# Four cross-attention layers on eight cores: query weights times keys formed ahead in place of query projections, the inputs and layer 0's first work rearranged, and key tables of one layer at a time

## The chip, the cores and the metric

The kernel runs on all eight cores of one Trainium2 chip, on two dies of four cores. Every core takes two of the sixteen sequences and runs the same program on them; the cores don't talk to each other. The metric is the device time of the slowest core in microseconds (us). Engines are called TensorE (PE, its weight loads PEld), VectorE (DVE), ScalarE (ACT), GpSimd (POOL) and SyncE (SP, which issues the loads). A core computes from SBUF and PSUM; TensorE writes into PSUM only.

## The reference

Four layers of cross-attention are run one after the other on x (16 sequences of 256 tokens, 256 wide), all over the same context (16 x 77 keys, 512 wide). Layer 0 has 16 heads of 16 over 4 groups of keys, with an rmsnorm ahead. Layers 1 to 3 are these, with 16 heads of 64 and each its own weights:

```python
def layer(x, ctx, mask_A, mask_B, Wq, Wk, Wv, Wo, bo, tok_A, tok_B):
    q, k, v = x @ Wq, ctx @ Wk, ctx @ Wv              # 256 x 1024, 512 x 1024, 512 x 1024
    q, k, v = [a.reshape(B, -1, 16, 64).transpose(0, 2, 1, 3) for a in (q, k, v)]
    logits = einsum('bhqd,bhkd->bhqk', q, k) * 64 ** -0.5
    col_bias[:, tok_A] = -20 * (1 - mask_A)[:, None]  # the same for every head and sequence
    col_bias[:, tok_B] = -20 * (1 - mask_B)[:, None]
    probs = softmax(logits + col_bias)
    return (probs @ v).transpose(0, 2, 1, 3).reshape(B, 256, 1024) @ Wo + bo + x
```

## The kernel before

x lies transposed: channels over the partitions in two chunks (`CT` = 2), the 512 tokens of the core's two sequences along the free dimension. Scores and probabilities have 128 tokens over the partitions and 8 heads x 77 keys along the free dimension. A layer has `STEPS` = 8 steps `k`, one for each of sequence `b` (2), half of the heads `m` (2) and token tile `q` (2). In the texts below a step is counted by these numbers, 0 to 7.

What a step of layers 1 to 3 does, by engine. `score` puts a step's scores into two PSUM banks: first a product of `penalty` and `key_is`, which puts the masks' penalty on the named keys, then a product of queries and keys for each head. `shift` (VectorE) takes the row maximum (`top`) and subtracts it (`ex`), `exponents` (ScalarE) takes the exponential, `totals` (VectorE) the row sum (`total`) and its reciprocal (`recip`), `normalise` (GpSimd) the probabilities. Two steps later `turn` transposes them on TensorE (and `rest` the keys past the 64th of two steps), and ScalarE and VectorE split them into two parts `pT_hi` and `pT_lo`. Such a pair of fp32r values, high part and what it leaves, stands for one fp32 value: a product is made of three fp32r products (high by high, high by low, low by high). `attend` multiplies the turned probabilities with `u`, which is values times `Wo`, formed ahead, into `out_ps`; `result` adds to x, and `x_parts` splits the new x into `x_hi` (ScalarE) and `x_lo` (GpSimd).

Besides there is work of its own pace, in jobs: `k` and `v` make keys and values of a couple of head pairs (four of each in a layer), `q` the queries of a sequence and a couple (eight in a layer, each 12 fp32r products of the split weights `wq_hi`, `wq_lo` with the split x), `u` and `u_rest` the products of values and `Wo`. Every job writes into one bank of `work` in PSUM, which has three (`WORK = 3`), in turn. `begin` waits until the job three places earlier has been emptied:

```python
def emptied(step):
    if step in SECOND:
        pe.wait_ge(lo_done, SECOND[step] + 1)   # VectorE has taken its part
    else:
        pe.wait_ge(hi_done, JOB[step] + 1)      # ScalarE has
```

For `u` and `turn` ScalarE first copies the whole bank (the high part) and VectorE then subtracts it (the low part). For `k`, `v` and `q` each of the two takes half of the bank. VectorE waits for ScalarE's part (`hi_done`) before its own in every case.

The order of everything is one list, `ORDER`, made by `program_order` from the hand-written tables `fill(l, k)` and `last_steps`. Every engine walks this list and does its own part of each entry in that order, so a copy of a job stands behind the exponential and the row sum of the step if the job is in the second half of the pair (`before_norm`, `after_norm`) that `fill` gives. Jobs of the next layer (its keys, its first values, its first queries) lie in the steps of the layer before. Layer 0 is done in the same list with its own jobs (`q0`, `k0`, `v0`, `turn0`, `pv0`, `project0`), and holds the first keys, values and queries of layer 1. Weights are loaded by SyncE: `wkv` in four chunks a layer through two buffers, `wq` and `wo` whole.

Of the kernel before, what the change touches and what calls it, by code (L numbers as in the profile page):

```python
# [27 lines left out]
P = 128  # L28
# [38 lines left out]
def program_order():  # L67
# [15 lines left out]
    def q(l, b, *couples):  # L83
        return [(l, "q", (b, i)) for i in couples]

    def fill(l, k):

        if l == LAYERS:
            return [], []
        if l == 0:  # L90
            return [
                ([], some(0, "q0", 1) + some(0, "v0", 0)),
                ([], some(1, "k", 0)),
                ([], some(1, "k", 1)),
                ([], some(1, "k", 2) + some(1, "wq", 0)),
                ([], some(1, "k", 3) + some(1, "wq", 1)),
                ([], some(1, "v", 0)),
                ([], some(1, "v", 1)),
                (some(1, "v", 2), q(1, 0, 0, 1) + some(1, "v", 3)),
            ][k]  # L100
        if l == LAYERS - 1:
            return [
                ([], u(l - 1, 1, 1) + q(l, 0, 2, 3)),
                (some(l, "v", 1), some(l, "v", 2)),
                ([], u(l, 0, 0)),
                (some(l, "v", 3), q(l, 1, 0, 1) + some(l, "u_rest", 0)),
                ([], u(l, 0, 1)),
            ][k]
        n = l + 1
        return [  # L110
            ([], q(l, 0, 2, 3)) if l == 1 else ([], u(l - 1, 1, 1) + q(l, 0, 2, 3)),
            ([], some(l, "u_rest", 0)) if l == 1 else (some(l, "v", 1), some(l, "v", 2, 3)),
            ([], u(l, 0, 0)) if l == 1 else ([], u(l, 0, 0) + some(l, "u_rest", 0)),
            (some(n, "k", 0), some(n, "k", 1) + q(l, 1, 0, 1)) if l == 1 else (some(n, "k", 0), q(l, 1, 0, 1)),
            ([], u(l, 0, 1) + q(l, 1, 2, 3) + some(n, "wq", 0)),
            (some(n, "k", 2), some(n, "wq", 1)) if l == 1 else (some(n, "k", 1), some(n, "k", 2) + some(n, "wq", 1)),
            ([], u(l, 1, 0) + some(l, "u_rest", 1)),
            (some(n, "k", 3), q(n, 0, 0, 1) + some(n, "v", 0)),
# [37 lines left out]
def last_steps(l):  # L156
# [5 lines left out]
    def u(m):  # L162
# [3 lines left out]
        step("scores", 5) + step("q", (1, 2), (1, 3)) + step("turn", 3) + step("rest", 1) + step("exp", 5)  # L166
        + step("norm", 5)
# [8 lines left out]
JOBS = ("q0", "k0", "v0", "turn0", "pv0", "q", "k", "v", "u", "u_rest", "turn", "rest")  # L176
# [11 lines left out]
def build(nc, keys_in, queries_in, values_in, wkv, wq, wo, masks, tokens, out_dram):  # L188
    with ExitStack() as ctx:
# [10 lines left out]
        q0_words = sb("q0_words", [P, CT * C + CT * TOK + CT])  # L200
        wq0_sb = q0_words[:, 0:CT * C].rearrange("p (c n) -> p c n", c=CT)
        x = q0_words[:, CT * C:CT * (C + TOK)].rearrange("p (c t) -> p c t", c=CT)
        nw_sb = q0_words[:, CT * (C + TOK):]
# [5 lines left out]
        wq_sb = sb("wq_sb", [P, CT, PAIRS * P])  # L209
        wq_hi = sb("wq_hi", [P, CT, PAIRS * P], F32R)  # L210
        wq_lo = sb("wq_lo", [P, CT, PAIRS * P], F32R)
# [8 lines left out]
        kt = [sb(f"kt{n}", [P, PAIRS, KEYS]) for n in range(2)]  # L220
        vt = sb("vt", [P, PAIRS, KEYS])
        vr = sb("vr", [P, PAIRS, CB, SLOT])
        q_sb = sb("q_sb", [P, PAIRS, TOK])

        q_words = q_sb[:].rearrange("p j t -> p (j t)")
        k0d = q_words[:, 0:2 * CB * BFLAT].rearrange("p (m b n) -> p m b n", m=2, b=CB)
        q0_sb = q_words[:, 2 * CB * BFLAT:2 * CB * BFLAT + 2 * TOK].rearrange("p (m t) -> p m t", m=2)
        k0_sb = o0[:, 0, 0:2 * SK].rearrange("p (m n) -> p m n", m=2)
        v0_pad = sb("v0_pad", [P, CB, KVH0, PAD])
        u_hi = sb("u_hi", [P, CB, 2 * HT, C], F32R)  # L230
        u_lo = sb("u_lo", [P, CB, 2 * HT, C], F32R)
# [9 lines left out]
        with ExitStack() as first_layer:  # L241
            pT0 = [first_layer.enter_context(nc.sbuf_tensor(f"pT0_{n}", [P, 2 * HT, SQ], F32)) for n in range(2)]
        pT_hi, pT_lo = [], []
        for n in range(2):
            pT_hi.append(sb(f"pT_hi{n}", [P, HT, SQ], F32R))
            pT_lo.append(sb(f"pT_lo{n}", [P, HT, SQ], F32R))

# [16 lines left out]
        row_at = sb("row_at", [P, 3, 4])  # L264
        row_kind = sb("row_kind", [P, 3])
        is_token = sb("is_token", [P, LAYERS - 1, 4, SK])
        is_either = sb("is_either", [P, LAYERS - 1, 2, SK])
# [10 lines left out]
        q0_in = sem("q0_in")  # L278
# [23 lines left out]
        wq_hi_done = sem("wq_hi_done")  # L302
        wq_lo_done = sem("wq_lo_done")

        squared = sem("squared")
        summed = sem("summed")
# [40 lines left out]
        def parts(l, kind, i, pT, u, xp):  # L347
# [5 lines left out]
            if kind == "u_rest":  # L353
                return u[:, i, HP::HT, :], pair_of(bank(step))
            if kind == "turn":
# [11 lines left out]
        def _(sp):  # L367
# [9 lines left out]
            sp.dma_start(q0_words[:], queries_in).then_inc(q0_in, 16)  # L377
            sp.dma_start(v0_words[:], values_in).then_inc(v0_in, 16)
            for l in range(1, LAYERS):

                for n in range(2):
                    load_chunk(l, n)
                if l > 1:
                    sp.wait_ge(wq_lo_done, CT * (l - 1))
                sp.dma_start(wq_sb[:], wq[l - 1]).then_inc(wq_in, 16)
                load_chunk(l, 2)
# [12 lines left out]
        def _(pe):  # L399
# [7 lines left out]
            def emptied(step):  # L407

                if step in SECOND:
# [4 lines left out]
            def q0_job(m):  # L414
                out = begin((0, "q0", m))
                pe.wait_ge(wq0_scaled, 1)
                for c in range(CT):
# [668 lines left out]
```

## Time and profile before

| | |
|---|---|
| time, median of 3 runs (lowest to highest) | 252.22 us (251.69 to 252.72) |
| the profiled execution's own time | 253.28 us |
| its span on the slowest core, core 2 | 251.5 us |
| spans of the eight cores | 248.1 to 251.5 us |
| TensorE busy, weight loads | 233.6 us (93%), 202.2 us (80%) |
| VectorE, ScalarE, GpSimd busy | 155.9 us (62%), 96.6 us (38%), 74.8 us (30%) |
| loaded by a core | 20.51 MB, 84 GB/s over the span |

The profile is of one execution, with times from the first instruction of the slowest core. The time of an execution is its span and what lies around it. A busy share is that of the whole span; what a stage is limited by is read from the stretch itself. An fp32 product shows as two records in the trace, an fp32r product as one. Matmuls overlap in the array, so their spacing is what counts, not the mean length of a record.

### The profile page before, as it was taken

The page shows a single profiled execution, that of the slowest core. Times are in us where ns is not written, and L with a number is a line of the kernel's source. Part 1 is how long each engine was busy: PE and PEld are TensorE (multiplying, and loading weights), DVE is VectorE, ACT ScalarE, POOL GpSimd, SP SyncE. Part 2 cuts the span into 40 slices and gives each one's busy share as a digit, 9 for nine tenths or more (in the row PEclk, how much of TensorE's full clock was granted, in tenths as well). Part 3 has the DMA queues.
Part 4 walks back from the last instruction along what each step waited for, and adds up shares of the span by engine and source line. Part 5 has one row for each costly group of instructions (what it writes and reads, how often), then busy time and mean ns, then how long its engine had stood idle before and what let it go on. Part 6 is the DMA issues. An engine that isn't in the chain of part 4 may idle for free.

```text
span 251.5 us, 5207 instructions; the slowest of 8 cores (248.1 to 251.5 us)
## 1 busy us (share of the span) xinstructions
PE 233.6 (93%) x2152; PEld 202.2 (80%) x2152; DVE 155.9 (62%) x300; ACT 96.6 (38%) x212; POOL 74.8 (30%) x124
## 2 busy tenths in 40 slices
PE   1999996999989999999999999999999999999795
PEld 0568773979858889879899698896998978887694
DVE  0159899463578456785566575466754758668861
ACT  2324653243445324453232432544333324325430
POOL 5223364121224223642202231354312132222220
PEclk9999998599999999999999999999999999999999
DMA  6980417032600400004037600040224000000101
GB/s 157 301 304 3 167 53 285 16 154 65 272 0 3 167 3 0 3 0 169 5 163 233 270 3 0 3 167 3 89 82 167 3 0 0 3 0 4 42 3 42
DMA packets 3655, 21.37 MB, mean 85 GB/s; under 512 B 424, under 2 KB 944, under 8 KB 1328
## 3 DMA queue, kind: packets, MB, share of 16 engines
q1 hardware_dynamic: 3600, 21.03, 24.0%
q8 instruction: 17, 0.28, 0.4%
q14 instruction: 6, 0.05, 0.1%
q10 hardware_dynamic: 32, 0.01, 0.0%
HBM read 20.51 MB, written 0.52 MB: 84 GB/s over the span
## 4 chain that ended last, share of the span: by engine, by line
PE 77%; DVE 14%; ACT 3%; DMA 2%; issue 1%; POOL 1%; DVEq 0%; ACTq 0%
PE out_ps L596 18%; PE work L450 17%; PE work L463 14%; PE scores L536 8%; PE work L479 5%; PE work L548 3%; PE scores L532 3%; DVE ex L809 3%; DVE total L816 3%; DVE top L804 2%; DMA k_words<-keys_in 2%; PE work L428 2%; DVE u_lo L786 2%; PE work L555 1%; PE work L576 1%
## 5 line engine op out<-in xcount | busy, mean ns | idle before, releaser
L942 POOL TENSOR_TENSOR probs<-ex,recip 128x512 f32<-128x512 f32 x24 | 25.4, 1060 | 111.6 <-DVE recip L818 111.6
L450 PE MATMUL work<-k_words,wkv_sb 128*128 128x154 f32 x384 | 57.2, 305 | 0.3 <-DVE kt L780 0.3
L450 PEld LDWEIGHTS work<-k_words,wkv_sb 128*128 128x128 f32 x384 | 53.1, 195 | 3.2 <-issue 1.2
L596 PE MATMUL out_ps<-pT_hi,u_hi 128*128 128x256 f32 x120 | 35.2, 294 | 0.0
L816 DVE TENSOR_REDUCE total<-ex 128x8 f32<-128x616 f32 x32 | 25.4, 794 | 14.0 <-ACT ex L715 11.7
L596 PE MATMUL out_ps<-pT_lo,u_hi 128*128 128x256 f32 x120 | 33.9, 283 | 0.0
L596 PE MATMUL out_ps<-pT_hi,u_lo 128*128 128x256 f32 x120 | 33.9, 282 | 0.0
L786 DVE TENSOR_TENSOR u_lo<-work,u_hi 128x512 fp32r<-128x512 f32 x30 | 19.3, 680 | 15.8 <-ACT u_hi L684 15.8
L463 PE MATMUL work<-x_hi,wq_hi 128*128 128x256 f32 x96 | 28.5, 297 | 0.6 <-ACT vr L676 0.6
L715 ACT ACTIVATE ex<-ex 128x616 f32<-128x616 f32 x24 | 17.2, 718 | 29.2 <-DVE ex L809 29.1
L804 DVE TENSOR_REDUCE top<-scores 128x8 f32<-128x616 f32 x32 | 25.3, 789 | 4.0 <-PE scores L536 3.4
L809 DVE TENSOR_TENSOR ex<-scores,top 128x616 f32<-128x616 f32 x32 | 25.6, 800 | 3.1
L463 PE MATMUL work<-x_hi,wq_lo 128*128 128x256 f32 x96 | 27.1, 282 | 0.0
L463 PE MATMUL work<-x_lo,wq_hi 128*128 128x256 f32 x96 | 27.1, 282 | 0.0
L536 PE MATMUL scores<-kt,q_sb 64*128 64x77 f32 x384 | 24.3, 266 | 0.0
L596 PEld LDWEIGHTS out_ps<-pT_hi,u_hi 128*128 128x128 f32 x120 | 22.9, 191 | 1.5 <-issue 0.8
L684 ACT CAST u_hi<-work 128x512 fp32r<-128x512 f32 x30 | 16.2, 587 | 20.4 <-PE work L479 19.7
L536 PEld LDWEIGHTS scores<-kt,q_sb 64*128 64x128 f32 x384 | 24.0, 187 | 0.0
L786 DVE TENSOR_TENSOR pT_lo<-work,pT_hi 128x512 fp32r<-128x512 f32 (+1 forms) x36 | 20.4, 595 | 5.9 <-ACT pT_hi L684 5.8
L596 PEld LDWEIGHTS out_ps<-pT_lo,u_hi 128*128 128x128 f32 x120 | 22.9, 191 | 0.0
L596 PEld LDWEIGHTS out_ps<-pT_hi,u_lo 128*128 128x128 f32 x120 | 22.9, 191 | 0.0
L684 ACT CAST pT_hi<-work 128x512 fp32r<-128x512 f32 (+1 forms) x36 | 17.5, 518 | 7.9 <-PE work L548 7.0
(97 smaller groups left out, 336.7 us busy)
## 6 DMA issues: line engine op xcount, KB each, us to landing
wkv_sb<-wkv SPq DMA_DIRECT2D x12, 1024.0 KB, 5.5
wq_sb<-wq SPq DMA_DIRECT2D x3, 1024.0 KB, 8.6
wo_sb<-wo SPq DMA_DIRECT2D x3, 1024.0 KB, 4.9
q_words<-queries_in SPq DMA_DIRECT2D x1, 769.0 KB, 7.5
out<-q_words SPq DMA_DIRECT2D x4, 128.0 KB, 1.8
k_words<-keys_in SPq DMA_DIRECT2D x1, 436.0 KB, 4.8
v_words<-values_in SPq DMA_DIRECT2D x1, 387.0 KB, 8.5
mrow<-masks ACTq DMA_DIRECT2D x2, 4.0 KB
```

Of the source, the lines that this page charges most:

```text
L450: last = nc.tensor.matmul(out[:, j * KEYS:(j + 1) * KEYS], wkv_sb[n % 2][:, e, at:at + P], ctx_sb[:, e, :], start=(e == 0), stop=(e == ET ...
L463: last = nc.tensor.matmul(out[:, t * SQ:(t + 1) * SQ], wp[:, c, j * P:(j + 1) * P], xp[:, c, tokens_of(b)], start=(c == 0 and n == 0), sto ...
L479: last = nc.tensor.matmul(out[swapped][at:at + MAIN, i * C:(i + 1) * C], vt[rows, j, b * SK:b * SK + MAIN], wo_sb[rows, j, :], start=True, ...
L536: last = nc.tensor.matmul(out[s][:, t * SK:(t + 1) * SK], q_sb[rows, m * HP + t, ts], kt[l % 2][rows, m * HP + t, b * SK:(b + 1) * SK], st ...
L596: last = nc.tensor.matmul(out_ps[:, c, :], up[:, b, m * HT + t, cs], pp[s % 2][:, t, :], start=(m == 0 and c == 0 and t == 0 and i == 0), ...
L684: nc.scalar.copy(dst, src).then_inc(hi_done, 1)
L715: nc.scalar.activation(e, e, ACT.Exp).then_inc(exped, 1)
L786: nc.vector.tensor_tensor(dst, src, hi.bitcast(F32), ALU.subtract).then_inc(lo_done, 1)
L804: nc.vector.tensor_reduce(t, s, AX.X, ALU.max).then_inc(maxed, 1)
L809: nc.vector.tensor_tensor(ex[n % 3][:].rearrange("p (a h n) -> p a h n", a=2, n=SK), s, t.unsqueeze(3).to_broadcast((P, 2, HH // 2, SK)), ...
L816: nc.vector.tensor_reduce(total[n % 2][:], heads(ex[n % 3][:]), AX.X, ALU.add).then_inc(totalled, 1)
L942: nc.gpsimd.tensor_tensor(main, e[:, :, :, 0:MAIN], r.unsqueeze(3).to_broadcast((P, HP, 2, MAIN)), ALU.mult)
```

## The change

Queries are no longer made. A layer's scores are x times (Wq times keys): for every head the product g of its query weights (rows of `wq`, now loaded transposed) and its scaled keys, 256 channels x 77 keys, is made ahead (`g_jobs`) and split into `g_hi` and `g_lo`. A job `g` is of a couple `i`, a chunk of channels `c` and a half `s` of the rows; the two halves are filled by one call, into two banks. There are 16 such jobs (8 calls) in a layer. Scores are then made of 12 products of 128 rows by 308 columns (x split by g split) in place of 8 of 64 rows by 77 columns, and the penalty's two products have 128 rows. The split of `wq` goes. `fill` is written anew, with `v` jobs 1 to 3 of layer 1 moved from layer 0 into layer 1.

The rest: the load of layer 0's query weights and of x are two now, in that order; VectorE spreads `k0` ahead of ScalarE's copy; VectorE adds the squares of x's two chunks, and TensorE sums one chunk instead of two; scores of layer 0 wait for less. The tables of suppressed keys (`is_token`, `is_either`, `key_is`) were made for three layers at once in steps 4 to 6 of layer 0; they are made for the next layer in steps 4 and 5 of each. Keys `kt` have one buffer instead of two. `k0d` and `q0_sb` have places of their own.

```diff
     def fill(l, k):
...
         n = l + 1
         return [
-            ([], q(l, 0, 2, 3)) if l == 1 else ([], u(l - 1, 1, 1) + q(l, 0, 2, 3)),
-            ([], some(l, "u_rest", 0)) if l == 1 else (some(l, "v", 1), some(l, "v", 2, 3)),
...
+            ([], g(l, 2)) if l == 1 else ([], u(l - 1, 1, 1) + g(l, 2)),
+            (some(l, "v", 1), g(l, 3) + some(l, "v", 2)),
...
+            (some(n, "k", 1), g(n, 0) + some(n, "k", 2)),
...
+            (some(n, "k", 3), g(n, 1) + some(n, "v", 0)),
         ][k]
...
-            def q_job(l, b, i):
-                out = begin((l, "q", (b, i)))
-
-                pe.wait_ge(wq_lo_done, CT * l)
-                pe.wait_ge(x_lo_done, (l - 1) * CB + b + 1)
+            def g_jobs(l, i, c):
+
+                out = [begin((l, "g", (i, c, s))) for s in range(2)]
+                pe.wait_ge(lo_done, SECOND[l, "k", i] + 1)
+                if i == 0 and c == 0:
+                    pe.wait_ge(wq_in, 16 * l)
                 for t in range(2):
                     j = 2 * i + t
...
+                    for s in range(2):
+                        rows = slice(s * HD, (s + 1) * HD)
+                        last = nc.tensor.matmul(out[s][:, t * KEYS:(t + 1) * KEYS], wq_sb[rows, j, c * P:(c + 1) * P],
+                                                kt[rows, j, :], start=True, stop=True)
+                        if t == 1:
+                            last.then_inc(filled, 1)
...
-                    for t in range(HP):
-                        for s, rows in enumerate(halves):
-                            last = nc.tensor.matmul(out[s][:, t * SK:(t + 1) * SK], q_sb[rows, m * HP + t, ts],
-                                                    kt[l % 2][rows, m * HP + t, b * SK:(b + 1) * SK],
-                                                    start=False, stop=(t == HP - 1))
+                    for c in range(CT):
+                        for n, (xp, gp) in enumerate(((x_hi, g_hi), (x_hi, g_lo), (x_lo, g_hi))):
+                            for s in range(2):
+                                last = nc.tensor.matmul(out[s], xp[:, c, ts],
+                                                        gp[:, c, b, m, s].rearrange("p t n -> p (t n)"),
+                                                        start=False, stop=(c == CT - 1 and n == 2))
...
             def hi_part(l, kind, i):
-                dst, src = parts(l, kind, i, pT_hi, u_hi, x_hi)
+
+                if kind == "g" and l > 1 and i[0] % 2 == 0 and i[1:] == (0, 0):
+                    m = i[0] // 2
+                    act.wait_ge(scored, l * STEPS - (1 - m) * QT)
+                dst, src = parts(l, kind, i, pT_hi, u_hi, g_hi)
                 nc.scalar.copy(dst, src).then_inc(hi_done, 1)
...
             def lo_part(l, kind, i):
-                dst, src = parts(l, kind, i, pT_lo, u_lo, x_lo)
-                hi, _ = parts(l, kind, i, pT_hi, u_hi, x_hi)
+                dst, src = parts(l, kind, i, pT_lo, u_lo, g_lo)
+                hi, _ = parts(l, kind, i, pT_hi, u_hi, g_hi)
                 nc.vector.tensor_tensor(dst, src, hi.bitcast(F32), ALU.subtract).then_inc(lo_done, 1)
...
+            def squares():
+                dve.wait_ge(squared, 1)
+                nc.vector.tensor_tensor(ex[0][:, 0:TOK], ex[0][:, 0:TOK], ex[1][:, 0:TOK],
+                                        ALU.add).then_inc(squares_added, 1)
...
-                    elif l == 0 and i == 4:
-                        keys_named()
-                    elif l == 0 and i == 5:
-                        keys_named_by_pair()
-                    elif l == 0 and i == 6:
-                        keys_suppressed()
+                    elif l + 1 < LAYERS and i == 4:
+                        keys_named(l + 1)
+                    elif l + 1 < LAYERS and i == 5:
+                        keys_suppressed(l + 1)
```

How the program stands at two places, row by row (line, operation, output and inputs, shape of the output; xN is N in a row). First TensorE in step 5 of layer 2, from the scores of step 5 to those of step 6, before:

```order
L532 MATMUL scores<-key_is,penalty 128x308 x2
L536 MATMUL scores<-kt,q_sb 128x77 x8
L450 MATMUL work<-k_words,wkv_sb 128x154 x16
L548 MATMUL work<-ident,probs 128x128 x4
L532 MATMUL scores<-key_is,penalty 128x308 x2
L536 MATMUL scores<-kt,q_sb 128x77 x8
```

And after the change, the same step (L542 and L537 are scores, L452 keys, L466 the g products of one couple in two calls, L554 turned probabilities):

```order
L542 MATMUL scores<-g_lo,x_hi 128x308 x2
L542 MATMUL scores<-g_hi,x_lo 128x308 x2
L452 MATMUL work<-k_words,wkv_sb 128x154 x8
L466 MATMUL work<-kt,wq_sb 128x154 x8
L452 MATMUL work<-k_words,wkv_sb 128x154 x8
L554 MATMUL work<-ident,probs 128x128 x4
L537 MATMUL scores<-key_is,penalty 128x308 x2
L542 MATMUL scores<-g_hi,x_hi 128x308 x2
```

Of two key jobs in a row one stays in its place, and a couple's g stands between them. Each call of it takes the next two of the three banks.

Second VectorE in the same step, before:

```order
L804 TENSOR_REDUCE top<-scores 128x8
L809 TENSOR_TENSOR ex<-scores,top 128x616
L780 TENSOR_SCALAR kt<-work 128x154
L816 TENSOR_REDUCE total<-ex 128x8
L818 RECIPROCAL recip<-total 128x8
L780 TENSOR_SCALAR kt<-work 128x154
L786 TENSOR_TENSOR pT_lo<-work,pT_hi 128x4x128
L804 TENSOR_REDUCE top<-scores 128x8
```

And after the change:

```order
L798 TENSOR_REDUCE top<-scores 128x8
L803 TENSOR_TENSOR ex<-scores,top 128x616
L875 TENSOR_TENSOR key_is<-is_either 128x308
L779 TENSOR_SCALAR kt<-work 128x154
L810 TENSOR_REDUCE total<-ex 128x8
L812 RECIPROCAL recip<-total 128x8
L785 TENSOR_TENSOR g_lo<-work,g_hi 128x2x2x77 x4
L779 TENSOR_SCALAR kt<-work 128x154
L785 TENSOR_TENSOR pT_lo<-work,pT_hi 128x4x128
L798 TENSOR_REDUCE top<-scores 128x8
```

The four `g_lo` stand behind the row sum and its reciprocal, where the second key job's half stood; a third of `key_is` is new in this step.

## Rows read from the trace of the kernel before

**Rows 1.** Stretches of core 2: length, busy us (instructions) of each engine, granted clock, DMA.
```profile
62.30:119.30 57.00, 54.59 (x545) 47.71 (x544) 37.02 (x69) 23.83 (x49) 19.49 (x28) 1.00 0.19 72
119.30:186.00 66.70, 65.42 (x625) 59.16 (x625) 41.48 (x83) 25.25 (x58) 19.49 (x28) 1.00 0.26 96
186.00:236.40 50.40, 49.32 (x495) 43.62 (x494) 34.73 (x67) 18.64 (x42) 11.97 (x22) 1.00 0.06 22
```

**Rows 2.** Chain of waits in layer 2: start us, length us, what.
```profile
129.01 6.50 PE work L450 x48
...
157.72 3.10 PE work L463 x24
...
162.67 4.40 PE work L450 x32
...
167.50 0.34 PE scores L532 x2
167.84 0.85 PE scores L536 x16
168.69 3.78 PE out_ps L596 x30
...
182.29 2.10 PE work L450 x16
```

**Rows 3.** Chain of waits again: a job u and what follows it.
```profile
172.47 1.03 PE work L479 x16
...
174.15 0.70 DVE u_lo L786
...
174.89 0.66 PE work L548 x4
```

**Rows 4.** Chain of waits in layer 0.
```profile
12.66 1.69 PE scores L503 x16
...
32.14 2.80 DVE is_token L867
...
37.79 2.32 DVE is_either L874
```

**Rows 5.** Timeline: two of eleven query products: start, length, engine, operation.
```profile
148.17 0.28 PE L463 MATMUL work<-x_lo,wq_hi 128*128 128x256 f32 x1
...
149.37 0.28 PE L463 MATMUL work<-x_hi,wq_lo 128*128 128x256 f32 x1
```

**Rows 6.** Groups of copies and subtractions: busy us, mean ns of one, idle before.
```profile
L786 DVE TENSOR_TENSOR u_lo<-work,u_hi 128x512 fp32r<-128x512 f32 x30 | 19.3, 680 | 15.8 <-ACT u_hi L684 15.8
...
L684 ACT CAST u_hi<-work 128x512 fp32r<-128x512 f32 x30 | 16.2, 587 | 20.4 <-PE work L479 19.7 <-PE work L493 0.7
...
L796 DVE COPY q_sb<-work 128x256 f32<-128x256 f32 x26 | 10.8, 415 | 14.8 <-ACT q_sb L695 13.0 <-ACT q_sb L692 1.3
...
L695 ACT COPY q_sb<-work 128x256 f32<-128x256 f32 x24 | 9.0, 374 | 21.2 <-PE work L463 21.0
```

**Rows 7.** Timeline: a step whose first job makes keys.
```profile
145.49 2.37 PE L450 MATMUL work<-k_words,wkv_sb 128*128 128x154 f32 x16
...
148.83 0.80 DVE L816 TENSOR_REDUCE total<-ex 128x8 f32<-128x616 f32 x1 [0.29 <-ACT ex L715]
...
149.66 0.20 DVE L818 RECIPROCAL recip<-total 128x8 f32<-128x8 f32 x1
```

**Rows 8.** Mean granted clock of three cores, with their spans.
```profile
core 1: 250.5 us, clock 0.985
core 2: 251.5 us, clock 0.984
...
core 4: 248.6 us, clock 0.991
```

**Rows 9.** Core 2 where TensorE stands longest in layer 0: a window.
```profile
44.00:48.00 4.00, 4.00 (x19) 3.89 (x16) 1.96 (x3) 1.08 (x2) 1.22 (x1) 0.50 0.00 0
```

**Rows 10.** The same place in the timeline.
```profile
42.25 1.94 PE L576 MATMUL work<-pT,v_pad 77*32 77x256 f32 x16 [1.90 <-DVE vr L776]
```

More of the change, by code:

```diff
@@ L165, in last_steps @@
     return (
-        step("scores", 5) + step("q", (1, 2), (1, 3)) + step("turn", 3) + step("rest", 1) + step("exp", 5)
-        + step("norm", 5)
+        step("scores", 5) + [(l, "u", (0, 1, swapped)) for swapped in range(2)] + step("turn", 3) + step("rest", 1)
+        + step("exp", 5) + step("norm", 5)
         + step("scores", 6) + step("turn", 4) + step("attend", (1, 0)) + step("exp", 6) + step("norm", 6)
@@ L175 @@
 ORDER = program_order()
-JOBS = ("q0", "k0", "v0", "turn0", "pv0", "q", "k", "v", "u", "u_rest", "turn", "rest")
+JOBS = ("q0", "k0", "v0", "turn0", "pv0", "k", "v", "g", "u", "u_rest", "turn", "rest")
 JOB = {step: n for n, step in enumerate(s for s in ORDER if s[1] in JOBS)}
@@ L345, in slot_of, with parts @@
             return s ^ (t & 1)
-        def parts(l, kind, i, pT, u, xp):
+        def parts(l, kind, i, pT, u, g):
             step = (l, kind, i)
@@ L354, in parts @@
                 return u[:, i, HP::HT, :], pair_of(bank(step))
+            if kind == "g":
+                i, c, s = i
+                return (g[:, c, :, i // 2, s, i % 2 * 2:i % 2 * 2 + 2, :].rearrange("p b t n -> p t b n"),
+                        bank(step)[:, 0:2 * KEYS].rearrange("p (t b n) -> p t b n", t=2, b=CB))
             if kind == "turn":
@@ L407, in emptied @@
             def emptied(step):
-                if step in SECOND:
+                if step in SECOND and step[1] != "k0":
                     pe.wait_ge(lo_done, SECOND[step] + 1)
@@ L452, in kv_job @@
                 last.then_inc(filled, 1)
-            def q_job(l, b, i):
-                out = begin((l, "q", (b, i)))
-                pe.wait_ge(wq_lo_done, CT * l)
-                pe.wait_ge(x_lo_done, (l - 1) * CB + b + 1)
+            def g_jobs(l, i, c):
[3 more added lines that the diff above has]
+                    pe.wait_ge(wq_in, 16 * l)
                 for t in range(2):
                     j = 2 * i + t
-                    for c in range(CT):
-                        for n, (wp, xp) in enumerate(((wq_hi, x_hi), (wq_hi, x_lo), (wq_lo, x_hi))):
-                            last = nc.tensor.matmul(out[:, t * SQ:(t + 1) * SQ], wp[:, c, j * P:(j + 1) * P],
-                                                    xp[:, c, tokens_of(b)], start=(c == 0 and n == 0),
-                                                    stop=(c == CT - 1 and n == 2))
-                last.then_inc(filled, 1)
+                    for s in range(2):
[4 more added lines that the diff above has]
+                            last.then_inc(filled, 1)
             def u_jobs(l, b, m):
@@ L497, in mean_squares @@
             def mean_squares():
-                pe.wait_ge(squared, 1)
+                pe.wait_ge(squares_added, 1)
                 pe.wait_ge(ones_set, 1)
                 for t in range(TOK // P):
-                    for c in range(CT):
-                        last = nc.tensor.matmul(scores[:, 2, t:t + 1], ex[c][:, t * P:(t + 1) * P], ones[:],
-                                                start=(c == 0), stop=(c == CT - 1))
+                    last = nc.tensor.matmul(scores[:, 2, t:t + 1], ex[0][:, t * P:(t + 1) * P], ones[:],
+                                            start=True, stop=True)
                 last.then_inc(summed, 1)
@@ L623, in _ @@
                     kv_job(l, kind, i)
-                elif kind == "q":
-                    q_job(l, *i)
+                elif kind == "g":
+                    if i[2] == 0:
+                        g_jobs(l, *i[:2])
                 elif kind == "u":
@@ L888, in _ @@
                     dve.wait_ge(head_rows_set, 1)
-                    dve.wait_ge(hi_done, JOB[l, kind, i] + 1)
+                    dve.wait_ge(filled, JOB[l, kind, i] + 1)
                     spread_keys0(0)
@@ L892, in _ @@
                 elif (l, kind, i) in SECOND:
+                    if (kind, i) == ("q0", 0):
+                        squares()
                     dve.wait_ge(hi_done, JOB[l, kind, i] + 1)
```

188 lines of the change are left out of this document (81 added, 107 removed).

## The prediction

> **What bounds the kernel now.** I read the stretches by stage first [rows 1]. Behind the first layer (from 62.3 us) TensorE is busy nearly all the time: 65.42 of 66.70 us in layer 2, while VectorE works 41.48 and ScalarE 25.25. The chain of waits says the same [rows 2]: scores, out_ps products, then keys, values, queries and turned probabilities, end to end on TensorE, with the other engines in it only briefly. Layer 2 takes the 66.7 us of its window, for eight steps. I count a step from the end of one set of scores to the end of the next. A step that holds two key jobs runs from 162.67 to 168.69: 4.40 for the keys, 0.34 + 0.85 for the scores, the turned probabilities between them, without a gap. The exceptions teach most [rows 3]: after the x16 that make u (172.47 + 1.03 = 173.50) TensorE needs a bank of `work` again and must let ScalarE copy (587 ns, [rows 6]), then VectorE subtract (0.70), and begins the transposes at 174.89: 1.4 us lost. Where query projections stood behind u (3.10 at 157.72, [rows 2]) this wait did not show. In layer 0 the chain runs over VectorE [rows 4], and TensorE is the one that waits.
>
> **What TensorE gains and loses.** Two query jobs are up to 3.10 us [rows 2], so 24 jobs, 12 pairs at 3.0, are some 36 us off. The keys' weights g take their place: 24 calls of four products with 64 rows and 154 columns, two passes each (the trace shows two records to such a product). Records of 154 columns in full height come every 0.13 us (16 in 2.10, [rows 2]). The halves of rows run side by side, as the scores' do: 16 records of 64 rows take 0.85 for eight pairs. So a call is 4 x 0.13 + 0.13 of start = 0.65, bounds 0.52 and 1.05 (no overlap at all). 24 x 0.65 = 15.6 us on.
> Scores today are 0.34 + 0.85 = 1.19 us [rows 2]. They become 14 products of 128 rows and 308 columns in fp32r. fp32r products of 256 columns follow each other every 0.12 us (ten from 148.17 to 149.37, [rows 5]); the lower bound for 308 columns is 0.128 (308 at 2.4 GHz), the upper 0.12 x 308/256 = 0.144. I take 0.136, the middle: 14 x 0.136 = 1.9, so +0.7 in each of 24 steps, 17 us (15 to 20).
> The Trainium skill (TensorE: Matmul & The Clock Gate, Back-to-back issue gap) gives columns / 2.4 + 2.5 ns; that is 0.109 us at 256 columns, where this trace has 0.12. By it 308 columns would be 0.131 and the 24 steps would gain 15 us instead of 17.
> Work alone is therefore -36 + 16 + 17 = -3 us. That is little, and it is not what decides.
>
> **The waits that come with it.** `work` has three banks. A g call fills two at once, and a couple needs two calls: the second needs the bank that the first has just filled. It must be emptied by ScalarE (g_hi) and then by VectorE (g_lo). Nothing stands between the calls on TensorE. Prices of the two, 308 elements: ScalarE between 374 ns (256) and 587 (512), take 0.42; VectorE between 415 (256, a copy) and 680 (512, the same subtraction), take 0.47 [rows 6]. A u call's copy begins 0.1 us behind its end; for g I take 0.2. So with idle helpers the second call waits about 0.2 + 0.42 + 0.47 + 0.05 = 1.1 us.
> Worse, the helpers are not idle. They take their work in program order, and g stands behind the exponentials and row sums of its step. In a step that begins with a key job [rows 7] (scores end at 145.5), VectorE has the row sum at 148.83, behind ScalarE's exponential, and its reciprocal until 149.86, so 4.4 us behind the scores. The first g call is through at 2.10 + 0.65 = 2.75; VectorE can subtract only from 4.4 to 4.85. TensorE waits 2.1 us. What was 6.0 with two key jobs becomes 2.1 (keys) + 0.65 + 2.1 wait + 0.65 + 2.1 (keys) + 0.45 (turn) + 1.9 = 9.95.
> Walked the same way, layer 2 after the change is: step 0: 3.8 out_ps + 1.0 u + 1.45 wait + 0.65 g + 1.15 wait + 0.65 g + 0.45 turn + 0.7 wait + 0.25 rest + 1.9 = 12.0. Step 1: values 2.1 + 0.65 + 2.35 wait (a value job's evacuation is 0.25 longer) + 0.65 + 2.15 + 0.45 + 1.9 = 10.25. Step 2: 3.8 + 1.0 + 0.45 + 1.0 wait + 0.25 + 1.9 = 8.4. Step 3: 2.1 + 1.45 wait (u_rest needs the values just made) + 1.0 + 2.1 + 0.45 + 1.9 = 9.0. Step 4 as step 2, 8.4; its u had queries behind it before. Step 5: 9.95. Step 6: 3.8 + 1.0 + 1.0 u_rest + 0.45 wait + 0.7 turn and rest + 1.9 + 0.25 = 9.1. Step 7: 9.95. The sum is 77.1 against 66.7, with 13.7 us of waits where today's two at 1.4 [rows 3] are most of what there is.
>
> **The other stages.** Layer 1 the same way: 8.3 + 10.25 + 6.6 + 9.0 + 8.4 + 9.95 + 9.1 + 9.95 = 71.6 against 57.0 [rows 1]; it also takes the three value jobs from layer 0 (6.4 us). Its step 0 is 1.0 head products + 0.65 + 2.6 wait + 0.65 + 0.9 turns + 0.6 wait + 1.9 = 8.3, its step 2 has layer 0's last projection in place of out_ps, its steps 1 and 3 to 7 are those of layer 2. Layer 3 up to its last step: 12.0 + 9.35 + 8.4 + 9.05 + 5.7 + 4.8 + 8.1 = 57.4 against 50.4: step 1 has no second value job but scores that wait 1.2 for the last g_lo; step 3 has two value jobs and no keys; 4 to 6 are as now, with a u job in place of two of queries and the longer scores. The last stretch, 15.1, is left as it is: it holds no queries.
> Layer 0 gains. Half of the 1.69 us of column sums [rows 4] goes, since VectorE adds the squares first (one 512-wide addition, done while TensorE makes the first q0): -0.8, and POOL, exponential and row sum behind it move with it. The split of the inputs changes nothing in this sum: x still lands behind the same bytes, ahead of the end of k0. Key tables for one layer of three: is_token 2.80 and is_either 2.32 [rows 4] become about a third, -3.4; the two later thirds stand in steps 4 of layers 1 and 2 behind 3.8 us of out_ps, where VectorE would be idle, so at nothing (2.0 us if that cover went). Against it, eight g_lo in layer 0 are +3.8 on VectorE. From its end three value jobs (6.4) and two queries (3.1) are gone, and its stretch at half clock (42.25 to 48, [rows 9, 10]: -2.9) is left out here and counted below. Against these stand 2.6 for the four g calls in steps 3 and 5 and 3.1 of the waits inside them that VectorE's own length does not hide. -0.8 - 3.4 + 3.8 - 6.4 - 3.1 - 2.9 + 2.6 + 3.1 = -7.1: the first scores of layer 1 end at 55.2 instead of 62.3.
> Sum: 55.2 + 71.6 + 77.1 + 57.4 + 15.1 = 276.4.
>
> **The clock.** On the profiled core TensorE had waited 1.90 us until 42.25, and its granted clock then stood at half, 1.2 GHz (0.50 in 44 to 48, [rows 9, 10]). Core 2 has a mean clock of 0.984, core 4 without that fall 0.991 [rows 8], which is 0.007 x 251.5 = 1.8 us for a fall. The walk holds nine pauses of 2.1 us or more. Three of the eight cores stand at 0.984 or 0.985 (two of them in [rows 8]), so I take three falls in eight pauses: 9 x 3/8 x 1.8 = 6 us; some falls will lie where VectorE sets the pace, so I add 4 (0 to 14). Span 280.4. The profiled execution took 253.28 for a span of 251.5 and lies 1.06 above the median of 252.22; 280.4 + 1.8 - 1.1 = **281 us**.
>
> **Rivals.**
> Forecast (0.71): 266 to 292, slower by 5 to 16%; the width is +-5 from the scores' and g prices, +-5 from g_hi and g_lo, the clock's 0 to 14.
> Half of the waits (0.12): if the g copies cost less than their neighbours, or if TensorE reaches g so late that the row sums are done, half of the 36 us of waits in the walk (13.7, 12.8 and 9.5 in layers 2, 1 and 3) stays: 276.4 - 18 = 258, with part of the clock's term 256 to 266. For it: in step 0 the 3.8 us of out_ps already cover the row sum. Against: odd steps have no such cover.
> More falls of the clock (0.05): every pause meets one on the slowest core, 9 x 1.8 = 16 us: 292 to 300.
> Not slower (0.12): the waits for banks are hidden. TensorE would have to find each bank emptied when a second g call begins, as three key or value jobs of 2.1 us in a row do now (6.50 at 129.01, [rows 2]). Then only waits of the kind of [rows 3] stay, some 7 us, and the time is 276.4 - 36 + 7 + 0.7 = 248, about 1.7% faster. It decides where the added waits sum to under 5 us, that is 0.4 us for each of the 12 couples, against 1.1 for one with idle helpers.
> The change not doing what it says: g_jobs needs no query of x, so its place in the order is free; I see no way in which it stays undone.
> Less than 0.5% could not be told from no change here. Chances: faster by over 0.5% 0.10, within 0.5% 0.03, slower by over 0.5% 0.87. Range for 8 in 10: 262 to 292.
>
> **What the profile after would show.** Queries gone, a g group of 192 matmul records; TensorE's largest waits ended by g_lo on VectorE, some 2 us each in odd steps and 1.1 in step 0; layer 2 at 77 us for the eight steps (under 70 would make the waits wrong); scores' products 0.13 to 0.144 us apart; layer 1's first scores ended at 55; TensorE's busy share down from 93% to about 82%; more slices of clock below 9. The forecast is wrong if VectorE's g_lo starts soon behind TensorE's first g call, or if the second call does not wait for it.

## The result and the profile after

The changed kernel takes 293.75 us (median of four executions, 292.66 to 295.44) against 252.3 us for the kernel before beside it: a ratio of 1.165, 95% interval 1.158 to 1.173. That is 12.8 us above the forecast and just outside its range. Of b_tables two executions and of b_start, a_gfirst and a_short one each, in which a die or a single core ran longer at a lower clock, are left out below, from the medians too, and so are such executions of the kernel before beside them.

The page of the changed kernel, its own span first (engine: busy us, share, instructions), then the granted clock by fortieth of the span, and groups by line (busy us, mean ns of one, idle time before and what ended most of it):

```profile
span 290.9 us, 4866 instructions; the slowest of 8 cores (287.9 to 290.9 us)
...
PE 245.9 (85%) x1952; PEld 212.2 (73%) x1952; DVE 166.6 (57%) x333; ACT 99.2 (34%) x230; POOL 61.0 (21%) x118
...
PEclk9999889997999989979788999999897959999999
...
L466 PE MATMUL work<-kt,wq_sb 64*128 64x154 f32 x192 | 22.7, 360 | 25.8 <-DVE g_lo L785 15.2
...
L785 DVE TENSOR_TENSOR g_lo<-work,g_hi 128x308 fp32r<-128x308 f32 x48 | 20.4, 466 | 16.8 <-ACT g_hi L695 16.7
...
L695 ACT CAST g_hi<-work 128x308 fp32r<-128x308 f32 x48 | 17.5, 418 | 25.7 <-PE work L466 25.7
```

TensorE stood idle for 25.8 us ahead of the g products, more than half of its 45 us of idle time. The helpers' copies have the prices of the forecast (466 and 418 ns). And the row of the clock has eleven slices below 9. The waits, of the same core (us in total, times, longest):

```profile
PE work L466 <- DVE g_lo L785: 15.2, 9, 2.1
...
PE work L466 <- ACT g_hi L695: 7.2, 3, 2.8
```

The stretches of layers 1, 2 and 3 (to the end of its last scores) answer [rows 1], in the same columns:

```profile
55.72:132.65 76.93, 66.25 (x527) 58.64 (x527) 44.38 (x90) 25.79 (x64) 14.77 (x26) 0.93 0.21 69
132.65:214.63 81.98, 70.69 (x562) 63.43 (x561) 47.08 (x94) 26.26 (x64) 14.76 (x26) 0.94 0.22 78
214.63:275.60 60.97, 53.19 (x426) 46.78 (x425) 36.20 (x68) 19.34 (x44) 11.96 (x22) 0.92 0.05 20
```

Against [rows 1] layer 1 is 19.9 us longer, layer 2 15.3 and layer 3 10.6. The chain of waits of core 1, layer 2, steps 5 and 7, answers [rows 2] (start, length, what):

```profile
183.99 2.11 PE work L452 x16
...
186.32 0.72 ACT ex L717
...
187.06 0.80 DVE total L810
...
188.53 0.80 PE work L466 x8
189.33 2.30 PE work L452 x16
...
192.34 1.69 PE scores L542 x12
194.04 3.59 PE out_ps L602 x30
...
207.61 0.80 PE work L466 x8
208.41 3.95 PE work L452 x16
```

Between the two key jobs the chain leaves TensorE: the end of the exponential, the row sum, its reciprocal and g_lo, and only then the second g call, as foretold. Twelve products of scores take 1.69 us. In step 7 the same wait is followed by 16 products that take 3.95 us instead of 2.30. The granted clock of the two stretches says why (columns as before; the seventh is the clock):

```profile
208.41:212.36 3.95, 3.95 (x18) 3.93 (x19) 0.86 (x2) 0.73 (x2) 0.36 (x2) 0.57 0.18 77
189.33:191.63 2.30, 2.30 (x18) 2.30 (x19) 0.87 (x2) 0.74 (x2) 0.36 (x2) 1.00 0.44 182
```

Full clock in step 5, close to half (1.2 GHz) in step 7, behind pauses of the same length (1.7 us on TensorE's own timeline). On core 6 of the same execution step 5 is the one that meets it:

```profile
185.87 1.25 PE work L466 x8
187.12 3.47 PE work L452 x16
```

**A price for a fall, from one execution.** Since the eight cores run the same program and the falls differ from core to core, each step has its length with and without one, counted from the end of a set of scores to the next as in the prediction, and worked out from the chains of all cores:

| step of layer 2 | forecast, no fall | measured without a fall | with one |
|---|---|---|---|
| 0 | 12.0 | 12.08 | 13.1 (14.5 on core 5, where the fall is twice as long) |
| 1 | 10.25 | 10.43 (core 5 alone) | 12.03 |
| 2, 3, 4 | 8.4, 9.0, 8.4 | 8.43, 9.14, 8.42 | none |
| 5 | 9.95 | 10.05 | 11.68 |
| 6 | 9.1 | 9.01 | none |
| 7 | 9.95 | 10.05 | 11.74 |
| all eight | 77.1 | 77.6 | |

### The profile page after: what moved, and what is told of

The parts are those of the page before. It is cut to its first block, busy times and chain, and to the rows that moved or that the text cites. A ratio compares the mean times of both kernels' runs of the same rounds, so it can differ in the third digit from the quotient of the medians.

```text
span 290.9 us, 4866 instructions; the slowest of 8 cores (287.9 to 290.9 us)
## 1 busy us (share of the span) xinstructions
PE 245.9 (85%) x1952; PEld 212.2 (73%) x1952; DVE 166.6 (57%) x333; ACT 99.2 (34%) x230; POOL 61.0 (21%) x118
## 4 chain that ended last, share of the span: by engine, by line
PE 73%; DVE 14%; ACT 6%; issue 3%; DMA 2%; POOL 1%; SPq 0%; DVEq 0%; ACTq 0%
PE work L452 19%; PE out_ps L602 15%; PE scores L542 15%; PE work L466 5%; PE work L482 4%; PE work L554 3%; DVE total L810 3%; PE scores L537 3%; DMA x<-queries_in 2%; DVE u_lo L785 2%; PE work L571 2%; DVE ex L803 2%; DVE top L798 2%; DVE g_lo L785 2%; ACT u_hi L695 2%
## 5 line engine op out<-in xcount | busy, mean ns | idle before, releaser
L452 PE MATMUL work<-k_words,wkv_sb 128*128 128x154 f32 x384 | 61.9, 319 | 0.0
L452 PEld LDWEIGHTS work<-k_words,wkv_sb 128*128 128x128 f32 x384 | 57.6, 208 | 3.9 <-issue 3.3
L466 PE MATMUL work<-kt,wq_sb 64*128 64x154 f32 x192 | 22.7, 360 | 25.8 <-DVE g_lo L785 15.2
L466 PEld LDWEIGHTS work<-kt,wq_sb 64*128 64x128 f32 x192 | 16.7, 220 | 31.0 <-DVE g_lo L785 17.0
L602 PE MATMUL out_ps<-pT_hi,u_hi 128*128 128x256 f32 x120 | 34.4, 287 | 0.0
L785 DVE TENSOR_TENSOR g_lo<-work,g_hi 128x308 fp32r<-128x308 f32 x48 | 20.4, 466 | 16.8 <-ACT g_hi L695 16.7
L695 ACT CAST g_hi<-work 128x308 fp32r<-128x308 f32 x48 | 17.5, 418 | 25.7 <-PE work L466 25.7
L695 ACT CAST pT_hi<-work 128x512 fp32r<-128x512 f32 (+1 forms) x36 | 18.1, 520 | 11.9 <-PE work L554 9.9
L542 PE MATMUL scores<-g_lo,x_hi 128*128 128x308 f32 x96 | 22.0, 311 | 0.0
```

Of the source, the lines that this page charges most:

```text
L452: last = nc.tensor.matmul(out[:, j * KEYS:(j + 1) * KEYS], wkv_sb[n % 2][:, e, at:at + P], ctx_sb[:, e, :], start=(e == 0), stop=(e == ET ...
L466: last = nc.tensor.matmul(out[s][:, t * KEYS:(t + 1) * KEYS], wq_sb[rows, j, c * P:(c + 1) * P], kt[rows, j, :], start=True, stop=True)
L542: last = nc.tensor.matmul(out[s], xp[:, c, ts], gp[:, c, b, m, s].rearrange("p t n -> p (t n)"), start=False, stop=(c == CT - 1 and n == 2))
L602: last = nc.tensor.matmul(out_ps[:, c, :], up[:, b, m * HT + t, cs], pp[s % 2][:, t, :], start=(m == 0 and c == 0 and t == 0 and i == 0), ...
L695: nc.scalar.copy(dst, src).then_inc(hi_done, 1)
L785: nc.vector.tensor_tensor(dst, src, hi.bitcast(F32), ALU.subtract).then_inc(lo_done, 1)
```

## Experiments

Theory A: the waits for banks inside a couple's g make most of the loss, and the clock's falls behind them the rest. Rivals: the added products alone (B); or the falls are by chance and not tied to the pauses (C).

**a_split: another job between the two calls of a couple.** The work is the same; only the order is another. Besides the lines shown, the couples of steps 0 and 1 and of layer 0 are split in the same way, the next layer's first keys stand ahead of `u_rest` in step 3 instead of behind it, and in layer 3 a value job moves from step 3 to step 1.

```diff
-            (some(n, "k", 1), g(n, 0) + some(n, "k", 2)),
+            (some(n, "k", 1), g(n, 0, 0) + some(n, "k", 2) + g(n, 0, 1)),
...
-            (some(n, "k", 3), g(n, 1) + some(n, "v", 0)),
+            (some(n, "k", 3), g(n, 1, 0) + some(n, "v", 0) + g(n, 1, 1)),
```

> The changed kernel with a key or value job between the two calls of each couple of g, and keys of the next layer ahead of u_rest in step 3; no work is added or left out. Theory (waits for the banks that g has just filled, and the half clock behind them): step 0 of layer 2 falls from 13.1 to about 10.2 us, step 1 from 12.0 to 10.9, step 3 from 9.2 to 7.8, steps 5 and 7 from 10.05 and 11.7 to 8.7; with fewer falls of the clock the whole comes to 262 us (256 to 270). Rival (the longer work itself, scores and g, costs the 40 us): the order matters little, 285 to 294.

Measured: 266.58 us, ratio to the kernel before 1.055 (1.053 to 1.058). Spans are 262.6 to 264.5 us and mean clocks 0.994 to 1.000. One piece of the chain in step 5 of layer 2, and then TensorE's timeline there (start, length, engine, line, operation):

```profile
167.63 0.33 DVE kt L779
```

```profile
167.11 0.80 PE L466 MATMUL work<-kt,wq_sb 64*128 64x154 f32 x8
168.00 2.37 PE L452 MATMUL work<-k_words,wkv_sb 128*128 128x154 f32 x16
170.30 0.80 PE L466 MATMUL work<-kt,wq_sb 64*128 64x154 f32 x8
```

No pause is left. While TensorE makes the first g call, VectorE empties the bank of the keys (until 167.96); the next keys go there, and behind them the second call finds its banks empty. The step is 8.66 us instead of 10.05 or 11.68; step 7, forecast at 8.7, came to 9.6, with short waits left ahead of its transposes and its scores. The order alone gives back 27 us of 41: some 15 of it are falls of the clock that no longer come (counted below, where the prediction is answered), and layers 1 to 3 are 11.5 us shorter than in the changed kernel without falls, 3 of which are the wait of `u_rest` in step 3 of layers 1 and 2.

The other 14 are not B's alone. The same stretches on core 2 of a_split, which met no fall, against [rows 1] (columns as there):

```profile
52.40:120.04 67.64, 62.68 (x528) 53.91 (x529) 44.19 (x90) 25.72 (x64) 14.78 (x26) 1.00 0.25 79
120.04:193.14 73.10, 67.12 (x563) 58.90 (x562) 46.84 (x94) 26.09 (x64) 14.79 (x26) 1.00 0.28 87
193.14:248.45 55.31, 49.37 (x427) 43.13 (x426) 36.08 (x68) 19.23 (x44) 11.99 (x22) 1.00 0.07 23
```

TensorE is busy for 179.2 us here and for 169.3 before. Of these 9.9 us, 6.4 came over from layer 0 with three value jobs, so the added products net of the queries are some 3.5 us. It stands idle for 16.9 us here and for 4.8 before: waits for banks are left in steps 0 and 1 and behind the u calls, and they are the larger part of the 14.

**a_busy: TensorE kept at work during the wait.** Ahead of its second bank the second call makes its first bank's product four times over; nothing else is brought forward.

```diff
+                if c == 1:
+                    out = [begin((l, "g", (i, c, 0)))]
+                    for turn_ in range(4):
+                        for t in range(2):
+                            nc.tensor.matmul(out[0][:, t * KEYS:(t + 1) * KEYS], wq_sb[0:HD, 2 * i + t, P:2 * P],
+                                             kt[0:HD, 2 * i + t, :], start=True, stop=True)
+                    out.append(begin((l, "g", (i, c, 1))))
```

> The changed kernel, where the second call of a couple first makes the product of its free bank four times over (the same values each time, 2.1 us) and only then waits for the other bank. It adds TensorE work that lies in the wait and takes the pause away, not the wait. If falls of the clock behind these pauses are what the forecast missed (30.6 to 37.4 us of a core at half clock against 6.8), most of them go and the time is 283 us (278 to 288). Rival (the clock falls cost nothing, since TensorE is waiting anyway, and the miss is in the scores' and g's own length): 294 or more, as the second half can no longer run beside the first (+0.25 in each of 12 couples, 297).

Measured: 287.71 us, 1.139 (1.131 to 1.147). Span and mean granted clock of three cores, and then the chain of core 3, which saw no fall, in step 7 of layer 2:

```profile
core 3: 280.2 us, clock 1.000
core 4: 280.4 us, clock 1.000
core 5: 284.6 us, clock 0.982
```

```profile
198.44 2.23 PE work L462 x15
...
201.33 2.30 PE work L452 x16
```

The repeated products (L462) fill the wait, and no core has a fall in the odd steps, where each core of the changed kernel has four to six of them. A few stay in step 0 of layers 2 and 3, which has two waits, one ahead of its first call, and one on core 5 in the last stretch. So the falls go where the pauses go, and C falls. Cores 3 and 4 are 10.5 us shorter than the slowest core of the changed kernel although their steps 0 are 0.9 us longer and their steps 1, 5 and 7 some 0.4 each (10.88, 10.51 and 10.45), together 4.7 us. Without these a kernel with no fall would have a span of 275.5 us. The walk said 276.4.

**a_gfirst: g ahead of the row sums.** It shortens the waits and changes no work.

```diff
-            (some(n, "k", 1), g(n, 0) + some(n, "k", 2)),
+            (some(n, "k", 1) + g(n, 0), some(n, "k", 2)),
```

> The changed kernel with g ahead of the exponential and the row sum of its step (odd steps of layers 1 to 3) in the order that all engines follow. If the wait is mostly the queue behind the row sums (4.4 us behind the scores), the wait of 2.1 falls to about 1.1 and nine odd steps lose 0.9 each, with some falls of the clock: 283 us (278 to 287). If it is only the bank's emptying, it stays at 294.

Measured: 280.83 us, 1.116 (1.106 to 1.125), spans 273.0 to 279.1 us. The chain in step 7 of layer 2:

```profile
197.61 0.78 PE work L466 x8
198.38 0.41 ACT g_hi L695
...
198.81 0.49 DVE g_lo L785
...
199.40 0.80 PE work L466 x8
```

With idle helpers the wait is 1.0 us (197.61 + 0.78 = 198.39, to 199.40), where the prediction had 1.1. Steps 5 and 7 are 9.40 us and none meets a fall; those that are left lie in layer 0, in step 0 and on one core in step 1 of layer 3. Against the steps without a fall in the changed kernel (10.05, and 10.43 for step 1) the queue behind exponential and row sum is 0.65 of 1.7 us in steps 5 and 7 and 1.0 of 2.1 us in step 1. The rest is the copy and the subtraction themselves.

**a_short: how much the products weigh.** Scores of layers 1 to 3 without their third product, x_lo by g_hi, which is left out.

```diff
-                    for n, (xp, gp) in enumerate(((x_hi, g_hi), (x_hi, g_lo), (x_lo, g_hi))):
+                    for n, (xp, gp) in enumerate(((x_hi, g_hi), (x_hi, g_lo))):
```

> The changed kernel without the third product, low part of x by high part of g, in the scores of layers 1 to 3 (less accurate scores): 10 products of 308 columns instead of 14 in 24 steps. A product was 0.142 us, so 24 x 4 x 0.142 = 13.6 us of TensorE go. If TensorE's work is on the path all along, 280 us; if the waits take it up, 288 to 294.

Measured: 281.58 us in one execution, slowest span 279.9 us, 11 less. Its scores in step 5 of layer 2:

```profile
187.87 0.28 PE scores L537 x2
188.15 1.12 PE scores L542 x8
```

Eight products take 1.12 us and twelve 1.69, so one takes 0.142 us and a fall-free step shortens by all that went: step 5 is 9.48 instead of 10.05, step 2 7.86 instead of 8.43. Added products in the scores cost their full length everywhere; they hide behind nothing. 24 x 0.57 = 13.7 us would have gone; 11 did, and this kernel's clock (0.926 on that core) is lower than the changed kernel's 0.935.

**b_tables, b_start, b_both: the rest of the change, on the kernel before.** b_tables makes the key tables one layer at a time; b_start has the two loads, the sum of squares on VectorE and k0 spread first; b_both has both; queries stay.

```diff
-                if n == STEPS:
-                    pe.wait_ge(tables, 1)
+                if l and k == 0:
+                    pe.wait_ge(tables, l)
...
-                    for c in range(CT):
-                        last = nc.tensor.matmul(scores[:, 2, t:t + 1], ex[c][:, t * P:(t + 1) * P], ones[:],
-                                                start=(c == 0), stop=(c == CT - 1))
+                    last = nc.tensor.matmul(scores[:, 2, t:t + 1], ex[0][:, t * P:(t + 1) * P], ones[:],
+                                            start=True, stop=True)
```

> The kernel before with one part of the change alone: key tables for one layer at a time. VectorE is left with 3.4 us less of is_token and is_either in steps 4 and 5 of layer 0, and TensorE's pause of 1.9 us ahead of 42.25 should go, and with it the fall of the clock on some cores: 3 to 5 us less, 248. Rival: TensorE has its own work queued by then and takes the gain back, within 1 us of before.

> The kernel before with another part alone: query weights and x of layer 0 as two loads, squares added on VectorE so that 8 records of column sums stand instead of 16, k0 spread ahead of ScalarE's copy. My prediction gave it 0.8 us; the changed kernel's first steps lie 2.8 us earlier than before's (15.22 against 18.00), so the splitting of the load may give 2 more. Theory: 2.8 us less, 249.5, if nothing takes it back. Rival: 0.8 us or nothing.

> The kernel before with both parts, start and tables, and queries as they were. If the gains add up, 6 to 8 us less, 245; if TensorE's own queue in layer 0 bounds them, no better than the better of the two, 248.

Measured: 251.47 us, ratio 0.997 (0.993 to 1.000); 251.80 us, 0.997 (0.995 to 0.999); and both together 248.22 us, 0.982 (0.979 to 0.984), faster than either kernel of the case. Alone each gives under 0.5%, so both theories (248 and 249.5 us) missed, and together they give the smaller of the two gains expected. On the slowest cores of the two single edits the clock still falls in layer 0, as in the kernel before; with both it does not. The end of layer 0 in b_start, then in b_both:

```profile
40.40 1.94 PE work L580 x16
42.33 4.41 PE work L454 x16
```

```profile
40.04 1.07 PE work L580 x16
41.11 2.30 PE work L454 x16
```

The same 32 products take 6.35 us behind the one wait and 3.37 us behind the other. In the profiled executions seven cores of b_both have a mean clock of 0.999 or more, and no core of the kernel before is above 0.992; in other executions some cores of it stand at 1.000 too.

**b_late and b_all: what made the tables dear.** In b_both the first `is_token` handles a third of the old elements, but at 2.24 us it is nearly as dear as the 2.80 of [rows 4]. The timeline of VectorE, and of GpSimd, in b_both (start, length, engine, line, operation):

```profile
30.51 2.24 DVE L877 TENSOR_TENSOR is_token<-keyno,tokf 128x308 f32<-128x308 f32 x1
...
36.18 2.23 DVE L887 TENSOR_TENSOR key_is<-is_either 128x308 fp32r<-128x308 f32 x1
```

```profile
30.06 2.36 POOL L963 TENSOR_TENSOR wq_lo<-wq_sb,wq_hi 128x1024 fp32r<-128x1024 f32 x1
...
35.73 2.35 POOL L963 TENSOR_TENSOR wq_lo<-wq_sb,wq_hi 128x1024 fp32r<-128x1024 f32 x1
```

Both end 0.3 us behind a `wq_lo`. In the changed kernel, which has no `wq_lo`, the same operations take 0.47 us. So b_late moves these two splits two steps later in the kernel before, and b_all does it in b_both:

```diff
-                ([], some(1, "k", 2) + some(1, "wq", 0)),
-                ([], some(1, "k", 3) + some(1, "wq", 1)),
-                ([], some(1, "v", 0)),
-                ([], some(1, "v", 1)),
+                ([], some(1, "k", 2)),
+                ([], some(1, "k", 3)),
+                ([], some(1, "v", 0) + some(1, "wq", 0)),
+                ([], some(1, "v", 1) + some(1, "wq", 1)),
```

> The kernel before with this move of the weights' split alone; tables of three layers at once as before. Theory: is_token (924 elements) falls from 2.88 to about the 1.11 us that key_is of 924 takes without wq_lo beside it, is_either from 2.40 to some 0.6; 3.5 us less on VectorE's chain, and the time 252.5 - 3.5 = 249 us. Rival: nothing, 252.5, if these are the operations' own prices.

> The kernel before with both arrangements (as b_both), and the split of the query weights of layer 1 (ScalarE's wq_hi, GpSimd's wq_lo) moved from steps 3 and 4 of layer 0 to steps 5 and 6. In b_both is_token and key_is, 308 elements each, took 2.24 and 2.23 us in layer 0, each ending 0.3 us behind GpSimd's wq_lo of 2.36 us that ran at the same time; in later layers, and in the changed kernel, which has no wq_lo, they took 0.47. Theory: VectorE's operation stands still while GpSimd's wq_lo runs. Then both take 0.47 us here, VectorE's chain in layer 0 is 3.5 us shorter, and the time is 248.2 - 3.5 = 244.7 us. Rival: the first use of a table costs these 2.2 us wherever wq_lo stands, then 248 us; or the two moved splits hold up the turned probabilities, also 248.

Measured: b_late 248.56 us, 0.985 (0.980 to 0.989); b_all **246.44 us, 0.976 (0.972 to 0.980)**, the fastest kernel of the study. VectorE in b_late, and in b_all:

```profile
31.73 1.11 DVE L867 TENSOR_TENSOR is_token<-keyno,tokf 128x924 f32<-128x924 f32 x1
36.30 0.63 DVE L874 TENSOR_TENSOR is_either<-is_token 128x462 f32<-128x462 f32 x1
...
40.67 2.33 DVE L883 TENSOR_TENSOR key_is<-is_either 128x924 fp32r<-128x924 f32 x1
```

```profile
30.89 0.47 DVE L877 TENSOR_TENSOR is_token<-keyno,tokf 128x308 f32<-128x308 f32 x1
...
35.45 0.47 DVE L887 TENSOR_TENSOR key_is<-is_either 128x308 fp32r<-128x308 f32 x1
```

The durations are as the theory had them (1.11, 0.63, 0.47). In b_late the collision has moved with the split: `key_is`, 1.11 us in the kernel before, takes 2.33 and ends 1.0 us behind a `wq_lo`:

```profile
39.66 2.36 POOL L957 TENSOR_TENSOR wq_lo<-wq_sb,wq_hi 128x1024 fp32r<-128x1024 f32 x1
```

That leaves nothing for the rival of a dear first use. b_late gave its 3.5 us and a little over, but not by the chain alone: on the cores that met no fall there, steps 6 and 7 of layer 0 went from 13.1 to 10.6 us, 2.5 less, and the rest is that no core meets a fall in them any more. b_all gave 1.8 of 3.5: steps 6 and 7 of layer 0 are 0.5 and 1.3 us shorter than in b_both (3.85 for 4.38, 6.77 for 8.06) on every core, and from 28 us on the chain lies on TensorE, which has no more to give there.

## Why the prediction was right and wrong

**Right: what costs, and where.** The second g call waits for the bank that the first has filled; VectorE's g_lo ends the wait, 2.1 us in step 1 and 1.7 in steps 5 and 7; with idle helpers it is 1.0. Without a fall of the clock layers 1, 2 and 3 measure 72.2, 77.6 and 57.7 us (where all eight cores met a fall, the same step of another layer is taken, and for step 1 of layer 3 the difference between the layers in a_busy), against 71.6, 77.1 and 57.4 in the walk. The last stretch is 15.3 for 15.1.

**Wrong: the term of the clock.** The prediction took three falls in eight pauses, 9 x 3/8 x 1.8 = 6 us, and added 4. On the profiled core layers 1 to 3 hold eight pauses with a fall behind them (one of them twice as long as the others), which cost 4.7, 4.4 and 3.3 us against the fall-free lengths. Layer 0 holds two more. Step 7 took 8.36 us there and 6.87 on six cores, 1.5 more. Steps 4 and 5 took 12.85 us on core 1 and 11.39 on core 5, the only core without a fall in them (the two steps on core 1, then on core 5, clock in the seventh column):

```profile
23.10:35.95 12.85, 9.75 (x74) 7.20 (x74) 9.17 (x22) 5.68 (x12) 3.09 (x3) 0.87 0.27 83
23.84:35.23 11.39, 8.29 (x74) 6.04 (x74) 9.18 (x22) 5.74 (x12) 2.98 (x3) 1.00 0.27 94
```

Together the ten cost 15.4 us, where the sum had 4. Without them the span would be 275.5 us, as a_busy gives it, 0.9 below the walk; 11.4 - 0.9 is the miss in the span, 290.9 against 280.4. The other 2 us of the 12.8 are where the profiled execution lay: 1.1 above its median in the kernel before, which the forecast carried over, and 1.1 below it here. The price of one, 1.0 to 1.7 us, was near the 1.8 taken; the count was not. Nor was the share of three cores in eight read soundly from the means of [rows 8]. In the kernel before cores 1, 2 and 5 have a fall in step 7 of layer 0, but cores 0, 1 and 3 have another in the last stretch, as core 0 here:

```profile
234.70:237.90 3.20, 3.20 (x23) 2.21 (x23) 1.71 (x5) 1.07 (x2) 1.52 (x3) 0.50 0.02 5
```

The 0.991 of core 4, taken for a core without a fall, has three stretches at 0.81 in it. A share read from one or two places says little on the twelve of the changed kernel. The rival "more falls of the clock", 292 to 300 us with a chance of 0.05, is what happened.

**Sizes that were off and did not show, by luck in part.** Scores take 2.07 us from their first product to the next job's, not 1.9: 0.142 us a product of g, near the upper bound of 0.144 and not the middle. Another 4 us in 24 steps. The Trainium skill (TensorE: Matmul & The Clock Gate, Back-to-back issue gap) would have 0.131; this trace differs, and its 0.142 stands. A g call takes 0.80 us, not 0.65, which would be 3.6 us more over 24. So work alone is -36 + 24 x 0.80 + 24 x (2.07 - 1.19) = some +4 us, not -3, which agrees with the 3.5 us of a_split. In the odd steps the longer g was paid out of the wait, whose end VectorE sets; jobs that I had rounded up (3.59 us for out_ps, where 3.8 stood) made up some more. That the steps of layer 2 still came out within 0.2 us of the walk is luck.

**Layer 0.** The first scores of layer 1 end at 55.72, forecast 55.2 with no fall in it. With two falls of 1.5 us taken off it is 52.7, so the nearness is luck and the sum was 2.5 too long. The start gained 2.8 us on the profiled cores (scores 0 end at 12.22 for 14.99), not 0.8; the spread between cores, 12.1 to 13.0 and 13.3 to 15.0, leaves 1.7 on average. And is_token and is_either fell to 0.47 and 0.32 us, below the third that I took, because `wq_lo` on GpSimd had stood in their way. I read 2.80 and 2.32 in [rows 4] as their own prices and never asked what ran beside them.

**The rivals.** "Half of the waits" fell: the copies have the prices of their neighbours, and the layers without falls are as long as the walk. "Not slower" fell for this order, whose waits are not hidden. Nor does a_split hide them all: it is 5.5% slower, with 12 us more idle time of TensorE in layers 1 to 3 than before. What the change would give with that gone, an estimate of 266.6 - 12 = some 254 us, no run here shows; it is no gain either, since the sum under the rival had -3 us of work.

## What to carry to other kernels

Where one call fills several banks of a small pool, count the emptying of each bank, queue included, before anything of its operands: put another job between two such calls. Price a pause of some 2 us amid dense products with its length and a fall of the clock behind it, not with a share read at another place. And a duration read from a trace is that operation beside what ran then; before scaling it, look at the other engine's row at the same time.

## What the runs showed of the hardware

Each core of the changed kernel makes twelve couples of g, and TensorE pauses in each for 1.4 to 2.8 us amid products on both sides (in step 0 of layers 2 and 3 for 1.4 and then 1.0). Behind eight of the twelve, ten on one core, came a stretch at half clock, 31 to 38 us in all of a span of 290. The pauses of 1.0 us in steps 5 and 7 of a_gfirst were followed by none. Repeated products in the pause removed the falls (a_busy). The Trainium skill (TensorE: Matmul & The Clock Gate, A second HAM failure mode: psum-queue depth-cycling) tells of a kernel whose cycling through PSUM banks left short idles between its groups of matmuls and let the clock oscillate; this trace agrees.

A VectorE operation on SBUF of 0.47 us took 2.24 us beside a 2.36 us subtraction of GpSimd, and 0.47 again when that was moved (b_all); one of 924 elements 2.88 us and 1.11 (is_token in the kernel before and in b_late), another 2.33 where the subtraction had moved beside it (key_is in b_late). The Trainium skill (GPSIMD Engine Reference, 1. Specifications) says that GpSimd's way into SBUF is shared with VectorE, with contention for VectorE operations that read two SBUF inputs; `is_token` (keyno, tokf) and `key_is` (two parts of is_either) are of that kind, and this trace agrees. The subtraction `ex`, which reads scores from PSUM, kept its 0.80 us beside the same `wq_lo` (at 38.98 us in b_all).
